# Register-addressed expert weights on TensorE in a decoder layer on eight cores

**Profiler page.** The page is one execution under the profiler, slowest core; times in us unless marked ns, Lnnn a source line. Parts: engine busy times, 40 slices in busy tenths (PEclk is TensorE's granted clock), DMA queues, the critical chain, the costliest instruction groups (busy, mean ns, idle before and its releaser), DMA issues.

```text
span 470.1 us, 12746 instructions; the slowest of 8 cores (463.6 to 470.1 us)
## 1 busy us (share of the span) xinstructions
PE 415.2 (88%) x4902; PEld 347.1 (74%) x4902; DVE 354.7 (75%) x979; ACT 252.4 (54%) x569; POOL 230.7 (49%) x308
## 2 busy tenths in 40 slices
PE   6669878977999989999999989997899998879995
PEld 6558677755878867887788777885788777657884
DVE  3667899999678899888988898688667676576433
ACT  2535646663587367636854567546564642533432
POOL 3746656322665553656357524752364334412665
PEclk9788989999999999999999999999999999999999
DMA  7656235410521233121313005221510040002201
GB/s 195 168 146 188 69 98 128 139 46 26 178 80 35 64 95 117 32 81 55 114 64 92 26 2 126 63 65 47 148 36 4 25 134 25 3 24 91 90 3 46
DMA packets 43849, 37.20 MB, mean 79 GB/s; under 512 B 5644, under 2 KB 40844, under 8 KB 42764
## 3 DMA queue, kind: packets, MB, share of 16 engines
q1 hardware_dynamic: 43788, 36.38, 27.0%
HBM read 21.38 MB, written 2.16 MB: 50 GB/s over the span
## 4 chain that ended last, share of the span: by engine, by line
PE 39%; DVE 29%; POOL 9%; issue 8%; ACT 7%; DMA 3%; SPq 3%; POOLq 0%; DVEq 0%; ACTq 0%
PE gate_up_bank L1264 11%; PE down_bank L1264 7%; PE score_bank L1441 5%; PE setup_bank L1264 5%; DVE top_score L1163 4%; POOL hidden_c L814 3%; PE out_bank L1470 3%; DVE gated L1230 2%; POOL hidden_lo L819 2%; SPq L657 2%; ACT probs L936 2%; PE out_bank L1264 2%; DMA ctxT_in<-in_ctxT 2%; PE out_bank L1478 2%; DVE hidden L1240 1%
## 5 line engine op out<-in xcount | busy, mean ns | idle before, releaser
L819 POOL TENSOR_TENSOR hidden_lo<-hidden_c,hidden_hi 128x256 f16<-128x256 f32 x70 | 46.9, 671 | 69.7 <-ACT hidden_hi L971 69.6
L1163 DVE TENSOR_REDUCE top_score<-score_bank 128x4 f32<-128x512 f32 x102 | 68.6, 685 | 11.4 <-PE score_bank L1441 10.9
L1264 PE MATMUL gate_up_bank<-xT_hi_ffn,wide_hi 128*128 128x256 f16 x280 | 77.0, 275 | 0.0
L1264 PE MATMUL gate_up_bank<-xT_hi_ffn,wide_lo 128*128 128x256 f16 x280 | 76.8, 274 | 0.0
L1264 PE MATMUL gate_up_bank<-xT_lo_ffn,wide_hi 128*128 128x256 f16 x280 | 76.8, 274 | 0.0
L814 POOL TENSOR_TENSOR hidden_c<-hidden,coef_rows 128x256 f32<-128x256 f32 x56 | 40.7, 726 | 54.9 <-DVE hidden L1240 48.3
L936 ACT ACTIVATE probs<-score_bank 128x512 f32<-128x512 f32 x102 | 59.6, 598 | 14.5 <-PE score_bank L1441 14.0
L971 ACT CAST hidden_hi<-hidden_c 128x256 f16<-128x256 f32 x70 | 28.3, 404 | 55.4 <-POOL hidden_c L814 52.2
L1230 DVE SCALAR_TENSOR_TENSOR gated<-tanh_sb,gate_up_bank 128x256 f32<-128x256 f32 x70 | 29.2, 417 | 29.7 <-ACT tanh_sb L957 29.4
L786 POOL TENSOR_SCALAR_AFFINE_SELECT probs<-probs 128x512 f32<-128x512 f32 x64 | 40.3, 644 | 13.9 <-ACT probs L936 13.7
L957 ACT ACTIVATE tanh_sb<-gate_up_bank 128x256 f32<-128x256 f32 x70 | 26.8, 382 | 21.1 <-PE gate_up_bank L1264 20.2
(11 more groups left out here) (289 smaller groups left out, 1224.3 us busy)
## 6 DMA issues: line engine op xcount, KB each, us to landing
coef_rows<-coef_scratch_ffn SPq DMA_DIRECT2D x7, 1024.0 KB, 5.3
x_in<-in_x SPq DMA_DIRECT2D x8, 256.0 KB, 3.4
ctxT_in<-in_ctxT SPq DMA_DIRECT2D x16, 128.0 KB, 3.3
x_again<-in_x SPq DMA_DIRECT2D x8, 256.0 KB, 3.0
q_packed_selfo<-self_qk_hi SPq DMA_DIRECT2D x64, 32.0 KB
k_packed_selfo<-self_qk_hi SPq DMA_DIRECT2D x32, 64.0 KB, 2.4
k_packed_crosso<-cross_qk_hi SPq DMA_DIRECT2D x32, 64.0 KB, 3.1
q_packed_crosso<-cross_qk_hi SPq DMA_DIRECT2D x32, 64.0 KB, 2.4
```

The costliest lines, as they stand in the source:

```text
L819: nc.gpsimd.tensor_tensor(f.hidden_lo[:, n % 2, :], f.hidden_c[:, n % 2, :], f.hidden_hi[:, n % 2, :], ALU.subtract).then_inc(f.hidden_lo_ ...
L1163: nc.vector.reduce_max((top_prompt if b in PROMPT[z] else top_score)[s][:, heads:heads + HG], bank[:, :].rearrange("p (h k) -> p h k", h=H ...
L1264: last = mm(dst, a, b, start=(n == 1 and not opened), stop=(closes and n == 3 * len(pairs)), skip_group_check=True)
```

**Old kernel.**

| | before |
|---|---|
| time, median of 3 runs | 471.63 us (471.51 to 472.83) |
| span of the profiled execution, slowest core | 470.1 us |
| spans of the 8 cores | 463.6 to 470.1 us |
| mean granted TensorE clock, die 0 and die 1 | 0.984 and 0.985 |
| TensorE matmuls busy | 415.2 us (88%), 4902 instructions |
| weight loads (beside the matmuls) | 347.1 us (74%) |
| VectorE, ScalarE, GpSimd busy | 354.7, 252.4, 230.7 us |
| chain that ended last, by engine | PE 39%, DVE 29%, POOL 9%, issue 8%, ACT 7% |

**Task.**

```python
x = x + _L0_attn_ref(_layernorm(x, axis=-1), ...)
x = x + _L0_xattn_ref(_layernorm(x, axis=-1), ctx_1024, ctx_1024, ...)
x = x + _L0_ffn_ref(_layernorm(x, axis=-1), ...)

# in _L0_ffn_ref: h = 256, d = 128, E = 8 experts, TOP_K = 2
router_probs = jax.nn.softmax(jnp.einsum('bsh,he->bse', x, router), axis=-1)
topk_probs, topk_idx = jax.lax.top_k(router_probs, TOP_K)
coef = jnp.sum(jax.nn.one_hot(topk_idx, E, dtype=x.dtype) * topk_probs[..., None], axis=2)
gate = jnp.einsum('th,ehd->etd', x_flat, experts_gate)
up = jnp.einsum('th,ehd->etd', x_flat, experts_up)
expert_out = jnp.einsum('etd,edh->eth', jax.nn.silu(gate) * up, experts_down)
routed = jnp.einsum('eth,te->th', expert_out, coef.reshape(b * s, E))
return routed.reshape(b, s, h) + shared_out
```

**Patch.** GpSimd writes the column numbers 0, 128, ... 896 to an integer tile in SBUF at the start. At the gate step of each routed tile TensorE's sequencer loads that tile's number into a register, and the slices of the gate, up and down weights are addressed by an expression of it. They were constants of the instruction before. The columns addressed, the matmuls and their order are the same ones. There are 8 blocks of 8 routed tiles, so 64 loads, and 18 matmuls of each tile, 1152 in all, have an address from a register. The addresses of a tile are 4 for gate (two halves of the model dimension, high and low), 4 for up and 2 for down.

```diff
--- before.py
+++ after.py
@@ -353,6 +353,7 @@
         units = sb("units", [P, UNIT_COLS], F16)
         causal_bf = sb("causal_bf", [P, SEQ], BF16)
         earlier = sb("earlier", [P, EXPERTS, EXPERTS], F32)
+        expert_column = sb("expert_column", [P, EXPERTS], mybir.dt.int32)
         minus_half = sb("minus_half", [P, NSEQ], F32)
 
 
@@ -741,6 +742,7 @@
         def _(pool):
             nc.gpsimd.memset(ident[:, :], 0.0)
             nc.gpsimd.memset(earlier[:, :, :], 1.0)
+            nc.gpsimd.iota(expert_column[:, :], pattern=[[P, EXPERTS]], base=0, channel_multiplier=0)
             for s in range(NSEQ):
                 nc.gpsimd.memset(top_parts[s][:, :].bitcast(F32), 0.0)
             nc.gpsimd.memset(units[:, :].bitcast(F32), TOP_UNIT_TWICE)
@@ -1284,6 +1286,13 @@
                     pe.wait_ge(released.sem, released.at(its_block))
 
             weights_seen = [0]
+
+            expert_at = {}
+
+            def expert_weights(name, kt, n):
+
+                c = WIDE[name] + expert_at[n]
+                return wide_hi[:, kt, bass.ds(c, P)], wide_lo[:, kt, bass.ds(c, P)]
 
             def weights_split(b, chunks):
 
@@ -1512,11 +1521,14 @@
                         if f.hidden_done.begun(fb, n - 1):
                             pe.wait_ge(f.hidden_done.sem, f.hidden_done.at(fb, n - 1))
                     half = int(kind == "up")
+                    if kind == "gate" and n >= SHARED_TILES:
+                        expert_at[n] = nc.tensor.value_load(expert_column[0:1, n - SHARED_TILES:n - SHARED_TILES + 1],
+                                                            min_val=0, max_val=(EXPERTS - 1) * P)
                     name, c = ("shared_" + kind, n * P) if n < SHARED_TILES else (kind, (n - SHARED_TILES) * P)
                     weights_split(b, chunks_until(name, c + P))
                     last = split_product(f.gate_up_bank[n % 2][:, half * T:(half + 1) * T],
-                                         [(w(name, kt, c, P), (xT_hi[z][:, kt, :], xT_lo[z][:, kt, :]))
-                                          for kt in range(KT)])
+                                         [(w(name, kt, c, P) if n < SHARED_TILES else expert_weights(kind, kt, n),
+                                           (xT_hi[z][:, kt, :], xT_lo[z][:, kt, :])) for kt in range(KT)])
                     if kind == "up":
                         last.then_inc(f.gate_up_done.sem, 1)
                 if kind == "coef_turn":
@@ -1538,9 +1550,9 @@
                     if n < SHARED_TILES:
                         weights = w("shared_down", n, 0, D)
                     else:
-                        c = (n - SHARED_TILES) * D
+                        c = expert_at[n] * KT
                         weights_split(b, len(CHUNKS))
-                        weights = down_hi[:, c:c + D], down_lo[:, c:c + D]
+                        weights = down_hi[:, bass.ds(c, D)], down_lo[:, bass.ds(c, D)]
                     for s in range(NSEQ):
                         a = slice(s * SEQ, (s + 1) * SEQ)
```

**Effect.** Run time went up by 2.6%.

| | before | after |
|---|---|---|
| time, median of 4 runs | 472.23 us | 484.84 us (483.03 to 486.51) |
| ratio | | 1.0261, 95% interval 1.0229 to 1.0293 |
| span of the profiled execution, slowest core | 470.1 us | 481.3 us |
| spans of the 8 cores | 463.6 to 470.1 us | 476.6 to 481.3 us |

The account below looks back on a forecast made before the run. TensorE was taken to bound the steady stretches; 64 us for loads plus 45 us for address instructions, less about 9 us of idle time, gave 100 us on 471.63: 572 us, range 505 to 660 us.

Parts of the forecast that it names:

- The step of the forecast that failed: In TensorE's stream: a load whose value the next instruction needs stops matmul issue; nearly all added stream length is paid.
- the loads' 64 us: 64 loads from SBUF into a register in TensorE's stream, at 1.0 us each: 64 us, bounds 17 to 154 us.
- the address instructions: Register instructions in TensorE's stream for 10 addresses a tile, two each at 0.055 us: 70 us, of which 45 were kept.
- idle time of TensorE: About 9 us of the added 109 us was to disappear in idle time that TensorE had anyway.
- The price of a load: Each register load in TensorE's stream: 1.0 us taken, between the last matmul's 0.27 us drain and a 2.4 us shortest median transfer.
- The rival: TensorE's sequencer runs far enough ahead to do loads and address sums under earlier matmuls; time stays about 472 us; chance 0.05.
- the direction: Whole kernel slower by over 0.3%, given a chance of 0.94.
- TensorE is what bounds the steady stretches: In the steady stretches TensorE is busy 95.58 and 92.05 us of 100, VectorE 84.69 and 72.22.

**Why the prediction was wrong.**

The change put 64 loads into TensorE's instruction stream. The step of the forecast that failed is that a load whose value the next instruction needs stops the matmuls, so that nearly all of what TensorE's instruction stream gains in length is paid. It stops only the handing over of further matmuls. Those handed over before go on, and half of the loads met 0.64 us or more of them, behind which the next matmul followed at the usual 0.109 us. The forecast took nothing off the loads' 64 us for this, 25 us off the address instructions, and 9 us for idle time of TensorE. The records of the new instructions add up to 55 us, and the kernel became 12 us longer.

**The main cause of the 12 us** is the part of each load's hold that the queue did not cover. The hold, from the load's start to the first matmul behind it where the queue is short, is 0.75 us in the median: 0.36 for the load, 0.29 for its bounds check, 0.10 for the first address. The 64 distances between matmuls that contain a load grew from 6.0 to 15.8 us, 9.8 of the 12.0 us by which the two profiles differ. The length of the hold was varied in both directions: 0.47 us without the check left 1.9 us added in those distances, 0.65 us with constant addresses 4.8 us, 0.75 us in the changed kernel 9.8 us, and 1.42 us with every load and check done twice 40.6 us and a time of 511.29 us. No fixed price for a load fits these together.

**Why the queue was short at half of the loads** can be read from the trace, though no run varied it. TensorE also waits for results of the other engines, and a load is not reached before these waits are met: of 512 loads on the eight cores none started sooner than 0.047 us after the last semaphore awaited ahead of it was raised, and 459 started within 0.35 us of that. A load that stands a few matmuls behind such a wait finds only these in the queue, and what the array had left.

**The price of a load**, forecast at 1.0 us within bounds of 0.27 and 2.4 us, was fair as a hold (0.75 us) and wrong as a cost: 9.8 / 64 = 0.15 us came out, under the lower bound. That bound took it for granted that the array drains at each load.

The Trainium skill, "DMA: Bandwidth & Descriptors", section "Latency and other measured facts", puts the floor of a tensor load at about 600 ns. This trace does not agree: the records have a median of 302 ns, and the next instruction of the sequencer starts 0.36 us behind the load's start.

**The address instructions** were forecast at 10 addresses a tile with two instructions each, 70 us, of which 45 were kept. The term was mis-sized twice. An address took one instruction and not two: there were 5 pairs a tile, 317 in all, each for a high and a low half, 0.078 us a pair by their records or 25 us. And the pairs stand apart between matmuls that start 0.11 us apart, so that the queue covers nearly all: 1.6 us came out in the distances that contain only them. Not all of that is theirs, as 1.2 of it stands ahead of down products, where TensorE also waits for GpSimd, and these distances grew by 0.6 us with constant addresses too. With 295 of the pairs kept and 8 loads in place of 64 the kernel took 477.61 us, where the changed one took 484.84.

**The two are not simply added.** The loads alone, with constant addresses, raised the mean span of the cores by 4.9 us, the addresses with 8 loads by 3.3 us, both in full by about 10. One cause can be named: the first address instruction stands behind the load and lengthens its hold from 0.65 to 0.75 us. At 0.65 us 50 of the 64 distances stayed under 0.2 us, at 0.75 us only 35.

**The rival** that the forecast named and gave 0.05, that the sequencer runs far enough ahead for all of it to be hidden, is the mechanism, but it reaches only half of the loads. At the others 3 to 9 matmuls were queued. At six of the 32 on the profiled core these were three or four short score matmuls that start 0.055 us apart, about 0.2 us against a hold of 0.75 us; at eight the last four of a down product, about 0.4 us. The forecast backed this rival with 0.27 us of work fed to the array every 0.11 us, which is a misreading: matmuls overlap, and one of 0.27 us keeps the next from starting for 0.11 us only.

The Trainium skill, "Advanced Engine Details and Errata", section "Sequencer Loop", says that a control instruction is run by the sequencer while other engine instructions can be read and queued. The trace does not bear that out for a load and its check: behind them, in the changed kernel, no matmul started sooner than 0.74 us after the load's start in any short queue of the eight cores, and with constant addresses, where the matmul needs nothing of the load, none sooner than 0.635 us.

**Right** were the direction, and that TensorE is what bounds the steady stretches: the other engines' busy time changed by 0.3 us at most, and lost array time appears at the end, 38 us of mean span for 40.6 us of added distances with every load done twice. The matmuls with a register address kept their 275 ns.

**Still open** are two parts. The kernel with only the integer tile and GpSimd's write of it was 0.25% slower (interval 0.02 to 0.48%); its mean granted clock was 0.9831 against 0.9846, which answers to 0.4 of the 0.7 us in mean span at the 2.8 us for 0.01 that the cores of these runs show, and a cause for the rest was not found. And without the bounds check the mean span fell by 4 us, but the time of the slowest core, 482.57 us without a run of 515.4 us, fell by only 2.3 us, which is within the spread.

**What to carry to other kernels.**

Price a register load in an engine's stream by its hold minus the work already queued in front of it, not by its duration: behind eight matmuls 0.11 us apart it was free, behind three or four short ones it cost 0.44 to 0.62 us. Look for the last semaphore wait ahead of the load, as the queue holds little more than what stands behind it where the array was nearly out of work. The curve is steep once the hold passes the queue, here 1.9, 9.8 and 40.6 us for holds of 0.47, 0.75 and 1.42 us, so a second load, or a check between the load and its use, can cost more than the load itself. Address arithmetic spread between matmuls cost little here; one load a block with constants added saved some 7 us over one load a tile.

**What the runs showed of the hardware.**

- A load of one integer from SBUF to a register of TensorE's sequencer has a record of 302 ns (296 to 517), and the next register instruction starts 0.36 us behind its start. The bounds check has 151 and 18 ns, an address pair 46 and 32 ns.
- At the 64 loads of the profiled core between 3 and 17 matmuls were handed over and not yet started, 0.18 to 1.84 us of work. How far TensorE's sequencer is ahead changes that much within one kernel. None of the 512 loads of the eight cores started sooner than 0.047 us after the last semaphore awaited ahead of it was raised.
- Weight loads and matmuls with an address from a register took 97 to 98 and 275 ns, as with constants.
